# Audio tower on eight cores: one key transpose, values slotted by transfers, biases as block-diagonal rows

## The diff under test

Keys are added up in one plain 128 x 128 block and turned once a tile; the copy out of PSUM is now a product with a matrix of ones and zeros that leaves each group's rows only. The pick matrices and their products go; 18 small transfers on SyncE's queue copy the values to their slots. The projection biases and the last layer's bias are turned by one product each, and VectorE makes block-diagonal rows of them, so that a product with ones adds them; for the last layer this product stands at the head of each accumulation, in place of GpSimd's additions. The third of the spread rows (bo) is loaded by a broadcasting transfer. The two others are spread from 128 partitions, of which 126 are zero. Scores and their mask lie at 23 columns a head instead of 32. The lists of all engines are put in another order; VectorE's and ScalarE's are shown here only where a step is new.

```diff
+           for s in range(CHUNK) for j in CHUNK_TILES[c] if max(at + s * SEQ, TILES[j][0]) < min(at + (s + 1) * SEQ, sum(TILES[j]))]
+          for c, at in enumerate(CHUNK_AT)]
 BLOCKS = 2 + PER
 PART = BLOCKS * P // 2
...
+            def slot_values(c):
+
+                sp.wait_ge(v_out, max(CHUNK_TILES[c]) + 1)
+                sp.wait_ge(slots_zero, 1)
+                for s, at, j, row, n in PIECES[c]:
+                    sp.dma_start(v_slots[s * Q + at:s * Q + at + n, c, :], v_rows[row:row + n, j, :]).then_inc(v_here[c], 16)
 
...
@@ -317,25 +330,30 @@
             load_rows(0)
             load_w(0)
             load_w(1)
+            load_b()
+            load_rows(1)
             load_w(2)
-            load_rows(1)
+            load_tables()
+            load_rows(2)
             load_w(3)
             load_w(4)
-            load_rows(2)
             load_gates()
-            load_tables()
-            load_b()
             load_wqkv(0)
             load_wqkv(1)
             load_wqkv(2)
             load_unit(0)
             load_unit(1)
+            load_unit(2)
             load_wo()
-            load_unit(2)
             load_unit(3)
             load_unit(4)
+            load_output_bias()
+            slot_values(0)
+            slot_values(1)
             load_unit(5)
             load_unit(6)
+            slot_values(2)
+            slot_values(3)
             load_unit(7)
             store(0)
...
-            def spread_qkv_bias():
+            def turn_qkv_bias():
 
                 pe.wait_ge(ident_set, 1)
                 pe.wait_ge(bias_lo_s, 1)
-                for n in range(BLOCKS):
-                    at = n % (BLOCKS // 2) * P
-                    mm = nc.tensor.matmul(wide[:, n // (BLOCKS // 2), at:at + P], bias_columns[:, n, :], ident, start=True, stop=True)
-                mm.then_inc(bias_spread, 1)
+                nc.tensor.matmul(turn_bank[:, 0:P], qkv_columns, ident, start=True, stop=True).then_inc(bias_spread, 1)
 
             def spread_row(r):
 
                 pe.wait_ge(ident_set, 1)
                 pe.wait_ge(rows_here, 16)
-                bank = (wide[:, 2, :], wide[:, 3, :], turn_bank[:])[r]
-                nc.tensor.matmul(bank, ident[0:len(ROWS), r:r + 1].broadcast_to([len(ROWS), P]), rows_raw, start=True, stop=True).then_inc(rows_spread, 1)
+                bank = wide[:, 2 + r, :]
+                nc.tensor.matmul(bank, ident[:, r:r + 1].broadcast_to([P, P]), rows_raw, start=True, stop=True).then_inc(rows_spread, 1)
 
...
-                for g in range(GROUPS):
-                    mm = nc.tensor.transpose(k_bank[j][:, g * P:g * P + m], k_pad[0:m, g * P:(g + 1) * P], ident[0:m, 0:m])
-                mm.then_inc(k_turned, 1)
+                nc.tensor.transpose(k_bank[j][:, 0:m], k_rows[0:m, :], ident[0:m, 0:m]).then_inc(k_turned, 1)
...
-            def v_slot(c):
-
-                pe.wait_ge(picks_set, len(PICKS))
-                pe.wait_ge(v_out, max(CHUNK_TILES[c]) + 1)
-                if c < 3:
-                    pe.wait_ge(qT_s, c + 1)
-                else:
-                    pe.wait_ge(part_sin, 4)
-                for j in CHUNK_TILES[c]:
-                    m = TILES[j][1]
-                    mm = nc.tensor.matmul(slot_bank[c], picks[0:m, PICKS.index((c, j)), :], v_rows[0:m, j, :],
-                                          start=(j == CHUNK_TILES[c][0]), stop=(j == CHUNK_TILES[c][-1]))
-                mm.then_inc(v_slotted, 1)
...
                     pe.wait_ge(s_shifted, c - 1)
-                nc.tensor.matmul(s_bank[c % 2][:], ident_r[:], mask_r[:].rearrange("p a k -> p (a k)"), start=True, stop=True)
-                heads = s_bank[c % 2][:].rearrange("p (g e k) -> p g e k", g=GROUPS, k=Q)
+                bank = s_bank[c % 2][:, 0:HEADS * SEQ]
+                nc.tensor.matmul(bank, ident_r[:], mask_r[:].rearrange("p a k -> p (a k)"), start=True, stop=True)
+                heads = bank.rearrange("p (g e k) -> p g e k", g=GROUPS, k=SEQ)
                 for e in range(PER):
                     for s in range(CHUNK):
                         tok = CHUNK_AT[c] + s * SEQ
-                        mm = nc.tensor.matmul(heads[quadrant(s), :, e, 0:SEQ], qT[:, e, tok:tok + Q],
+                        mm = nc.tensor.matmul(heads[quadrant(s), :, e, :], qT[:, e, tok:tok + Q],
                                               kT[:, :, tok:tok + SEQ], start=False, stop=True, skip_group_check=True)
                 mm.then_inc(s_acc, 1)
 
...
@@ -569,11 +566,14 @@
 
             def f_product(bank, j, cols):
                 m = TILES[j][1]
+                bank = bank[0:m, 0:cols.stop - cols.start]
+                pe.wait_ge(f_bias_ready, 1)
+                nc.tensor.matmul(bank, bias_on[:, 0:m], f_bias[:].rearrange("p n q -> p (n q)")[:, cols], start=True, stop=False)
                 pe.wait_ge(f_lo_s, j + 1)
                 for k in range(KH):
                     pe.wait_ge(wf_lo_s, k + 1)
-                    mm = split_product(bank[0:m, 0:cols.stop - cols.start], (f_hi[:, j, k, 0:m], f_lo[:, j, k, 0:m]),
-                                       (wf_hi[:, k, cols], wf_lo[:, k, cols]), k == 0, k == KH - 1)
+                    mm = split_product(bank, (f_hi[:, j, k, 0:m], f_lo[:, j, k, 0:m]),
+                                       (wf_hi[:, k, cols], wf_lo[:, k, cols]), False, k == KH - 1)
                 mm.then_inc(f_acc, 1)
...
-            def spread_f_bias():
+            def turn_f_bias():
                 pe.wait_ge(ident_set, 1)
-                pe.wait_ge(f_col_s, 1)
+                pe.wait_ge(f_col_lo_s, 1)
                 pe.wait_ge(angles_out, 1)
-                for k in range(KH):
-                    mm = nc.tensor.matmul(turn_bank[:, k * P:(k + 1) * P], f_col[:, k:k + 1].broadcast_to([P, P]), ident, start=True, stop=True)
-                mm.then_inc(f_bias_acc, 1)
+                nc.tensor.matmul(turn_bank[:, 0:P], f_columns, ident, start=True, stop=True).then_inc(f_bias_acc, 1)
...
             warm_up()
+            x_turn(0, 0)
+            x_turn(0, 1)
+            turn_qkv_bias()
             spread_row(0)
             spread_row(1)
-            x_turn(0, 0)
-            x_turn(0, 1)
-            spread_row(2)
-            spread_qkv_bias()
-            fold_turn(0)
             x_product(0, 0)
             x_turn(1, 0)
+            x_turn(1, 1)
             x_product(0, 1)
+            fold_turn(0)
             x_product(0, 2)
-            x_turn(1, 1)
+            x_turn(2, 0)
+            x_turn(2, 1)
             x_product(0, 3)
+            x_product(1, 0)
+            x_product(1, 1)
             x_product(0, 4)
             x_product(0, 5)
             x_product(0, 6)
-            x_turn(2, 0)
             x_product(0, 7)
-            x_product(1, 0)
-            x_product(1, 1)
-            x_turn(2, 1)
-            fold_turn(1)
             x_product(1, 2)
-            y_fold(0)
             x_product(1, 3)
             x_product(2, 0)
-            turn_angles()
+            y_fold(0)
             x_product(1, 4)
             x_product(1, 5)
+            turn_angles()
+            fold_turn(1)
             x_product(1, 6)
+            x_product(1, 7)
+            turn_f_bias()
+            y_fold(1)
             x_product(2, 1)
-            x_product(1, 7)
-            y_fold(1)
             x_product(2, 2)
-            spread_f_bias()
             x_product(2, 3)
             x_product(2, 4)
             x_product(2, 5)
+            x_product(2, 6)
+            fold_turn(2)
             h_turn(0)
-            x_product(2, 6)
             x_product(2, 7)
-            fold_turn(2)
+            y_fold(2)
             project(0, 0)
             project(0, 1)
-            k_turn(0)
             h_turn(1)
-            y_fold(2)
             unit_product(0)
             unit_product(1)
+            project(1, 0)
+            k_turn(0)
             q_turn(0)
-            project(1, 0)
-            v_slot(0)
             project(1, 1)
             h_turn(2)
+            scores(0)
             k_turn(1)
-            scores(0)
             project(2, 0)
             q_turn(1)
             project(2, 1)
             scores(1)
-            v_slot(1)
             k_turn(2)
+            unit_product(2)
             q_turn(2)
-            unit_product(2)
-            v_slot(2)
-            scores(2)
-            v_slot(3)
             unit_product(3)
             values(0)
+            scores(2)
             scores(3)
             values(1)
             unit_product(4)
             unit_product(5)
+            wo_tile(0)
             values(2)
-            wo_tile(0)
+            unit_product(6)
...
-            def add_ffn_bias(j):
-                m = TILES[j][1]
-                pool.wait_ge(f_bias_ready, 1)
-                pool.wait_ge(h2_normed, j + 1)
-                nc.gpsimd.tensor_tensor(h[0:m, j, :], h[0:m, j, :], f_bias[0:m, :], ALU.add).then_inc(out_biased, 1)
...
-            def pick_matrices():
-
```

(127 more changed lines are left out.)

261 lines of the change are left out of this document (122 added, 139 removed).

## The computation

```python
h = tok(x)                                    # patches of 16 frames, layer_norm, @ W + b, layer_norm with g2, b2
h = h + attn(_layernorm(h), Wq, bq, Wk, bk, Wv, bv, Wo, bo)
h = h + ffn(_layernorm(h), pweight, nweight, exps, ...)

# attn: 16 heads of 32, 4 groups of keys and values, causal within 23 tokens
Q = (x @ Wq + bq).reshape(B, T, N_HEAD, D_HEAD); K = ...; V = ...
Q = _rope(Q, POS); K = _rope(K, POS)
scores = jnp.einsum('bghtd,bgsd->bghts', Q, K) * scale
W = jax.nn.softmax(jnp.where(mask, scores, neg), axis=-1)
out = jnp.einsum('bghts,bgsd->bghtd', W, V)   # ... @ Wo + bo

# ffn: the weight comes from 4 bit planes, the bias too
soft = jax.nn.sigmoid(pweight) - jax.nn.sigmoid(nweight)
weight = jnp.einsum('oin,n->oi', soft, exps * mask) * scale[0]
bias_raw = jnp.einsum('on,n->o', pbias - nbias, bexps)
bias = _bit_ste(bias_raw, NBITS) * biasscale[0]
return jnp.einsum('bsi,oi->bso', input, weight) + bias
```

## The kernel as it stood

| | |
|---|---|
| time, median of 3 runs | 102.72 us (102.3 to 103.2) |
| the profiled execution's own time | 101.79 us |
| its span on the slowest core | 100.0 us (all cores: 97.6 to 100.0) |
| TensorE busy | 88.6 us (89%), 743 matmuls |
| VectorE busy | 74.4 us (74%), 153 instructions |
| ScalarE busy | 52.1 us (52%), 86 instructions |
| GpSimd busy | 43.5 us (44%), 87 instructions |
| GpSimd, copies into the pick matrices | 6.9 us, x24 |
| GpSimd, last layer's bias added | 3.8 us, x3 |
| transfers | 15.58 MB, units of 1 MB land 8.6 to 15.0 us after issue (medians by buffer) |
| granted TensorE clock | 1.00 in every stretch of this core |

### One profiled run, no edit

One profiled execution on the slowest core, in us unless ns is written; L12 is line 12 of the kernel. 1 busy time (PEld: TensorE's weight loads), 2 busy tenths in 40 slices (PEclk: granted clock), 3 DMA queues, 4 the chain that ended last, 5 costly groups with the idle time before them and its releaser, 6 DMA issues. The chain is left out here.

```text
span 100.0 us, 2110 instructions; the slowest of 8 cores (97.6 to 100.0 us)
## 1 busy us (share of the span) xinstructions
PE 88.6 (89%) x743; PEld 64.6 (65%) x743; DVE 74.4 (74%) x153; ACT 52.1 (52%) x86; POOL 43.5 (44%) x87
## 2 busy tenths in 40 slices
PE   6999999749999995989984799969997999999990
PEld 1334886337678883976973689736554678677880
DVE  0135799999988999999998298987995568933621
ACT  1307959145783283942635794529755934763000
POOL 7400528999971276075727022295032020179000
DMA  3959998799973000199999992000968000000152
GB/s 35 300 152 315 332 313 214 159 247 278 244 233 115 20 0 0 48 255 222 295 329 313 234 336 74 7 0 20 358 164 310 3 0 0 0 0 7 42 184 76
DMA packets 13158, 15.58 MB, mean 156 GB/s; under 512 B 1014, under 2 KB 10998, under 8 KB 13148
## 3 DMA queue, kind: packets, MB, share of 16 engines
q1 hardware_dynamic: 12854, 15.42, 52.8%
q10 hardware_dynamic: 294, 0.03, 0.3%
HBM read 14.70 MB, written 0.75 MB: 154 GB/s over the span
## 5 line engine op out<-in xcount | busy, mean ns | idle before, releaser
L350 PE MATMUL s_bank<-weights,acts 128*128 128x512 f32 (+1 forms) x24 | 10.4, 433 | 2.1 <-DVE weights L1160 2.0
L971 POOL TENSOR_TENSOR q_stage<-row_stage,with_sin 128x256 f32<-128x256 f32 (+1 forms) x6 | 6.3, 1055 | 9.4 <-DVE with_sin L1262 9.4
L352 PE MATMUL s_bank<-weights,acts 128*128 128x512 f32 (+1 forms) x24 | 9.5, 394 | 0.0
L351 PE MATMUL s_bank<-weights,acts 128*128 128x512 f32 (+1 forms) x24 | 9.4, 394 | 0.0
L350 PE MATMUL wide<-weights,acts 128*128 128x512 f32 (+2 forms) x24 | 9.0, 374 | 0.0
L352 PE MATMUL wide<-weights,acts 128*128 128x512 f32 (+2 forms) x24 | 8.6, 357 | 0.0
L351 PE MATMUL wide<-weights,acts 128*128 128x512 f32 (+2 forms) x24 | 8.6, 357 | 0.0
L351 PE MATMUL wide<-wqkv_lo,hT_hi 128*128 128x384 f32 (+1 forms) x24 | 8.1, 337 | 0.0
L352 PE MATMUL wide<-wqkv_hi,hT_lo 128*128 128x384 f32 (+1 forms) x24 | 8.1, 337 | 0.0
L350 PE MATMUL wide<-wqkv_hi,hT_hi 128*128 128x384 f32 (+1 forms) x24 | 8.1, 336 | 0.0
L350 PEld LDWEIGHTS s_bank<-weights,acts 128*128 128x128 f32 (+1 forms) x24 | 4.5, 187 | 4.3 <-issue 3.3
(11 more groups left out here) (183 smaller groups left out, 252.5 us busy)
## 6 DMA issues: line engine op xcount, KB each, us to landing
unit_stage<-in_ffn_units SPq DMA_DIRECT2D x2, 1024.0 KB, 13.1
q_stage<-in_ffn_units SPq DMA_DIRECT2D x2, 1024.0 KB, 15.0
row_stage<-in_ffn_units SPq DMA_DIRECT2D x2, 1024.0 KB, 8.6
w_stage<-in_ffn_units SPq DMA_DIRECT2D x2, 1024.0 KB, 10.3
w_stage<-in_W SPq DMA_DIRECT2D x3, 512.0 KB, 10.3
w_stage<-in_Wqkv SPq DMA_DIRECT2D x3, 512.0 KB, 5.3
row_stage<-in_x_rows SPq DMA_DIRECT2D x2, 512.0 KB, 10.7
w_stage<-in_Wo SPq DMA_DIRECT2D x4, 256.0 KB, 4.9
```

Source lines behind the costliest of these rows:

```text
L350: nc.tensor.matmul(bank, lh, rh, start=first, stop=False)
L351: nc.tensor.matmul(bank, lh, rl, start=False, stop=False)
L352: return nc.tensor.matmul(bank, ll, rh, start=False, stop=last)
L971: nc.gpsimd.tensor_tensor(q_rows[0:m, dst], with_cos[0:m, src], with_sin[0:m, src], ALU.add).then_inc(roped_q, 1)
```

## Measured

The kernel now needs 8.7% less time.

| | before | after |
|---|---|---|
| time, median (lowest to highest, runs) | 102.51 us (102.09 to 103.2, 4) | 94.8 us (93.32 to 97.48, 4) |
| the profiled execution's own time | 101.79 us | 93.32 us |
| span of the slowest core (all cores) | 100.0 us (97.6 to 100.0) | 91.4 us (88.5 to 91.4) |

The ratio after / before is 0.913 [0.902, 0.924]. So the change gains about 8.9 us, where 2.7 us were predicted: the time fell out of the low end of the range.

The account below looks back on a forecast made before the run. VectorE was taken to bound the kernel beside TensorE up to about 54 us, TensorE nearly alone from 66 us. Gains 2.0 - 0.7 + 0.8 + 0.6 = 2.7 us gave 100.0 us, 97.3 to 102.6 in 8 of 10 cases.

Parts of the forecast that it names:

- one wait that products of the second tile would cover: Opening: TensorE's 1.98 us stand for a weight split, with products of the second tile now ahead of it.
- The pick matrices (6.9 us) lay on GpSimd, off the path: nothing.: Middle of the kernel: removing GpSimd's 6.9 us of pick matrices was claimed to gain nothing.
- With VectorE full I charge 0.7 us net.: Opening stretch: VectorE gains two block-diagonal bias products, some 1.6 us, and shorter key additions; a net loss of 0.7 us.
- The opening: Before TensorE's first product: 4.5 us less TensorE work from spreads and bias passes, not all kept; 2.0 us gain counted.
- The middle: Nine key turns, one slotting product and three quarters of the output bias spread leave TensorE, 1.5 us; 0.8 us counted.
- The end: Slotting products go (0.64, 0.42 us), four last-layer bias products cost 0.7, unpadded score masks return 0.2; net gain 0.6 us.
- The other side: Value transfers behind unit loads on SyncE's queue land 4 us late, VectorE's added work paid in full: about 104 us.

## Looking back

### Why the prediction was right in direction and wrong in size

**The main cause.** The kernel went from 102.5 to 94.8 us (ratio 0.913 [0.902, 0.924], about 8.9 us) because the lists were put in another order and the values' slotting left TensorE's and GpSimd's lists. Neither the order nor the operations gain by themselves: with all the new operations in the old order the kernel took 106.8 us (ratio 1.043), and with all the old operations in the new order 108.65 us (1.065). Taken off the finished kernel, the order costs 13.0 points of ratio (6.2 for the part before the first projection, 7.0 for the attention part), and the slotting of values by transfers 6.9 points: with it alone made the old way the kernel took 100.0 us, ratio 0.982 [0.974, 0.989], so a small gain stays. These overlap, so they don't add up to the 8.7 points gained. The prediction priced the new order only as one wait that products of the second tile would cover; for the rest of it there was no term, and that is the largest thing that it left out.

Part of each of these costs is a lower TensorE clock on the cores that were slowest. The spans of the cores whose granted clock was 0.995 or more tell what is left without it (they are few in some runs, and not picked at random):

| kernel | mean span at full clock | above the kernel after |
|---|---|---|
| after | 90.5 us (26 spans) | |
| pick copies put back, unread | 92.3 us (6) | 1.8 us |
| TensorE's removed work put back as repeats | 92.0 us (32) | 1.5 us |
| values slotted by products again | 95.7 us (4) | 5.2 us |
| attention part in the old order | 94.4 us (10) | 3.9 us |
| opening in the old order | 97.2 us (4) | 6.7 us |
| all lists in the old order | 101.6 us (5) | 11.1 us |

The order stays the largest, and more of it lies in the opening than the ratios say.

**"The pick matrices (6.9 us) lay on GpSimd, off the path: nothing."** This step failed most clearly. With nothing but the 24 copies put back, unread, the kernel took 97.85 us: 4.4 points, of which 1.8 us are left on cores at full clock. GpSimd was busy only 44% of the time, but its list is fixed, and behind the copies stood a small inverse root that VectorE's update of h waits for, and h feeds all that follows. How dear they are depends on the order: that update waited 0.58 us for GpSimd in the kernel before, and 2.02 us with all the old operations in the new order. So "nothing" was off by half a microsecond at that place of the old order, and by far more in the new one, which is the one that had to be priced. In the kernel with the slotting put back the chain of waits runs through the copies (3.00 + 1.56 us), the root (0.54), VectorE (0.75) and into TensorE. With products and copies out of PSUM as well it took 100.0 us.

**"With VectorE full I charge 0.7 us net."** The new work cost what was expected, 0.96 and 0.65 us for the two block-diagonal products. But VectorE's busy time fell, from 74.4 to 68.9 us. I had read its busy share as work. In the kernel before about 6.0 us of it was VectorE standing in an operation while GpSimd ran: a six-column copy of 1.23 us that takes 0.17 after, an update of h of 1.76 that takes 0.75, three key additions of 0.81 to 0.87 that take about 0.3. In the kernel after there are none of these. The Trainium skill, "SBUF — State Buffer", section "Who interferes with whom", says that VectorE and GpSimd share a pair of ports under an exclusive lock, for a VectorE copy or scalar operation in a two-port mode, or for one with two inputs in SBUF beside a GpSimd operation that reads SBUF, and that whichever comes second is blocked completely; the trace agrees, as the six-column copy ended at 13.18 us and GpSimd's operation at 13.15. What the stalls are worth was tried for two of them: with the clearing memsets and the three additions of the output bias moved in GpSimd's list alone, the kernel before took 101.26 us, 1.7% less. About 1.0 us of that followed from one stall alone; the rest came together with an earlier start of GpSimd's own pick copies and inverse root, so it isn't shown to be a stall.

**The opening, "I count 2.0 us", less 0.7 for VectorE's work.** TensorE started the first product 1.4 us earlier and the first projection 3.1 us earlier, against 1.3 net. The cause I gave, 4.5 us less of TensorE ahead of its first product, carries little of it: the two row spreads that are left moved into that place (9.41 to 12.05 us), and with the repeats of the removed passes, turns and spreads the first projection began only 0.2 us later and the whole kernel took 95.09 us, 2.0 points more. It was the order that counted: with the old order in this part alone the kernel took 99.51 us. There the row spreads stand ahead of x's turns, and so does the turn of a fold ahead of the first product; the fold comes late, after a six-column copy by VectorE that is drawn out to 1.22 us.

**The middle, 0.8 us.** It was mis-sized most: between the first projection and the first product with values, TensorE gained another 6.9 us (from 3.1 to 10.0). I counted the turns and products that go from TensorE in a stretch of which I wrote that VectorE sets the pace, and gave VectorE's own part no term. With the old order in this part alone the kernel took 101.2 us, and four of its VectorE operations were drawn out again by 2.7 us together. At full clock this part costs 3.9 us; that the stalls are what makes it up isn't shown.

**The end, 0.6 us.** The terms were near one by one: the four bias products of the last layer, priced at 0.7 us, took 0.31, 0.32, 0.12 and 0.12 us from start to start, and the slotting products are gone. What the sum lacked was again the order. The slotting products stood ahead of the first product with values, so behind it little but the bias products was left, 0.7 us to be given back; 1.4 us of the 10.0 were. 1.9 us went between the first and second output projections, where a unit product and the values of one chunk now stand, 0.6 and 0.5 us were gained around that, and 0.5 us went again in the last layer, where the bias products stand.

**The biases.** With both made the old way the kernel took 93.58 us, ratio 0.923 [0.909, 0.937]: no difference shown. If the spread products and GpSimd's three additions that the change removes were on the path, it was by less than this run resolves.

**The other side, 104 us.** Value transfers late behind the unit loads did not happen. The unit loads landed 5.9 to 9.4 us after issue (8.6 to 15.0 before), and the first product with values started at 60.88 us directly behind a unit product, without a wait.

**What stays open.** The order's 13 points were not split further than in two parts. In the kernel before, two moves in GpSimd's list gave 1.7%, part of it by stalls removed; how much of the rest is stalls and how much is waits that a better order avoids, no run tells. The single turn of the keys and the third row's broadcasting transfer were run only together with other things. The place of the old steps in the new order was my choice, so the size of 1.065 is partly of my making: with the value products one step later in TensorE's list, and the biases, the key turns and the third row made the new way, it was 0.982, and those differences were not taken apart.

### What to carry to other kernels

Where engines run fixed lists, an engine at 44% can still be on the path: ask of each block of its work which small result stands behind it, and who waits for that. Before counting what a full engine gains or loses, compare each of its operations with others of the same form; those that take two to twelve times as long aren't all work, and the operation beside them on the other engine is the first to suspect. An experiment that adds a wait should be read on cores at full clock too: 24 small copies cost 4.4 points by the slowest core and 1.8 us without the clock. And price a new order of the lists as a term of its own: here it was worth 13.0 points on the finished kernel, against about 2 for the work that the prediction counted as removed from TensorE.

### What the runs showed of the hardware that was not expected

- **Memsets hold VectorE up too.** A three-column scalar operation of VectorE took 2.01 us beside the end of a weight split and four memsets of GpSimd, and ended with the last of them; with the memsets moved away it took 0.59, beside the end of the split alone, and 0.16 in the kernel after. It goes the other way as well: in the kernel after, a four-column operation of GpSimd started at 25.16 us, with VectorE's weight split at 25.14, and took 1.26 us, as long as that split (1.23), where its neighbours of four columns took 0.19 to 0.31.
- **Wide operations side by side can be harmless.** In the kernel after, GpSimd's weight split (start 18.91 us, 1.30 us) ran beside these two on VectorE's timeline, which have one input in PSUM and took no longer than usual:

```profile
18.95 0.68 DVE L1181 TENSOR_TENSOR probT<-wide,columns 128x512 f32<-128x512 f32 x1
19.55 0.68 DVE L1181 TENSOR_TENSOR probT<-unit_bank,columns 128x512 f32<-128x512 f32 x1
```

- **A wait of TensorE can cost as much again in clock, on some cores only.** In the kernel with the slotting put back, core 4 stood 2.09 and 0.63 us, and its granted clock then fell to 0.50; twelve products that start 0.23 us apart at 1.00 started 0.43 us apart, 2.3 us more. The Trainium skill, "TensorE: Matmul & The Clock Gate", section "What's actually happening", gives two levels, 1.2 and 2.4 GHz, and the trace agrees with its 0.50 and 1.00. Cores 3 and 7 of the same run waited 2.23 and 2.08 us and kept 1.00, and their spans were 96.2 and 95.8 us against core 4's 98.3. So part of what an experiment that adds a wait measures is the clock: with the whole old order core 2 had 1.00 throughout and a span of 101.5 us, the slowest core 0.951 and 104.2 us. Even so that core 2 stands 12.4 us above core 2 of the kernel after (89.1): the clock isn't the main cause.
- **At the very start the products are slower than the granted clock says.** In the kernel after the clock reads 1.00 from the first slice of the span, but the products at 13.26 and 13.69 us start 0.43 us apart, and those from 15.48 us on 0.23 to 0.24. What sets this isn't shown; for costing the opening it means that a pass ahead of the first product has to be taken at the rate of the rows there.
